# Convolution taps spread by TensorE, normalisation shared between two engines, and side work moved in an eight-core hybrid layer

## What was changed

1. The taps leave `rows` and become an input of their own, `taps_d`, one row of 1024 numbers that goes to one partition of `xs` as ACT's first transfer. PE multiplies a row of ones with it into two PSUM banks, and DVE multiplies `wx` by each bank into `wtap`. POOL's two products go. `conv_bias` is now issued by SP behind `rows`, on the same semaphore.
2. Groups 0 and 3 are normalised by ACT as x * lr + nm, with nm = -mean * lr made by DVE (`nmu`) and POOL (`nm`); DVE keeps groups 1 and 2.
3. The fillers are cut anew: per tile in `turn_rows`, some taken out, some put in between state products and output projections.
4. On POOL `sel_r` is made at the start, and the masking of M waits for the fourth `biased`. Copies for `after_half` and `after_half_r` go from DVE to ACT.
5. In attention ACT squares k ahead of copying it, PE makes half of the values later, and two score products become one, with the row and column factors multiplied beforehand (`rqk`).
6. Some semaphores are merged (`brow_made`, `gub_made`, `heads_zero`).

```diff
@@ hybrid_layer: SP, POOL @@
             sp.dma_start(rows[:, :], rows_d.partition_broadcast(P)).then_inc(row_in, 16)
+            sp.dma_start(conv_bias[:, :], bias_d[0:DI].partition_broadcast(P)).then_inc(row_in, 16)
...
+            link(pool.memset(sel_r[:, :, :].bitcast(F32), 0.0))
+            for at in (0, E):
+                ins = pool.affine_select(out=sel_r[:, :, :], in_=sel_r[:, :, :].bitcast(F32), compare_op=ALU.not_equal,
+                                         fill=1.0, base=-at, pattern=[[-1, E], [0, P]], channel_multiplier=1)
...
             power(lr[:, 0:4], lv[:, 0:4], 4, (ln_var, ln_rstd), 1)
+            def offsets(k, g):
+                pool.wait_ge(nmu_made, k + 1)
+                pool.wait_ge(ln_rstd, g + 1)
+                pool.tensor_tensor(nm[:, k, :], nmu[:, k, :], lr[:, 4 * g:4 * g + 4], ALU.mult).then_inc(nm_made, 1)
+            offsets(0, 0)
             power(lr[:, 4:8], lv[:, 4:8], 4, (ln_var, ln_rstd), 2)
-            pool.wait_ge(wx_in, 16)
-            pool.wait_ge(row_in, 16)
-            for half in range(2):
-                k = slice(half * TAPS // 2, (half + 1) * TAPS // 2)
-                pool.tensor_tensor(wtap[:, k, :], wx[:, :].unsqueeze(1).to_broadcast([P, TAPS // 2, DI]),
-                                   row("taps").rearrange("p (t c) -> p t c", t=TAPS)[:, k, :],
-                                   ALU.mult).then_inc(wtap_made, 1)
+            pool.wait_ge(row_in, 32)
...
+            offsets(1, 3)
...
+            pool.wait_ge(xb_ready, 4)
             for g in range(2):
                 pool.wait_ge(M_exp, g + 1)
@@ ACT @@
+            act.dma_start(taps_row, taps_d.unsqueeze(0)).then_inc(taps_in, 16)
             act.dma_start(cols[:, :], cols_d).then_inc(col_in, 16)
...
-            act.dma_start(conv_bias[:, :], bias_d[0:DI].partition_broadcast(P)).then_inc(cbias_in, 16)
...
+            def scaled(k, g):
+                act.wait_ge(nm_made, k + 1)
+                for i in range(4):
+                    t = 4 * g + i
+                    ins = act.activation(h[:, t, :], x[:, t, :], ACT.Identity, bias=nm[:, k, i:i + 1], scale=lr[:, t:t + 1])
+                ins.then_inc(h_scaled, 1)
+            scaled(0, 0)
             act.wait_ge(hT_psum, 1)
...
+            act.wait_ge(const_made, 2)
+            act.activation(after_half[0:CH, :], after[0:CH, :], ACT.Copy)
...
             softplus(HALVES, own_z, own_ln)
+            scaled(1, 3)
             rounded(2)
...
             act.wait_ge(k_psum, 1)
-            copy(kc[:, :], pT[1][:, 0:TOK], k_ready)
             act.activation(ksq[:, :, :, :], ..., ACT.Square).then_inc(sq_ready, 1)
+            copy(kc[:, :], pT[1][:, 0:TOK], k_ready)
@@ DVE @@
             stats(0)
             stats(1)
-            normalize(0)
+            dve.wait_ge(wx_in, 16)
+            for half in range(2):
+                k = slice(half * TAPS // 2, (half + 1) * TAPS // 2)
+                dve.wait_ge(taps_psum, half + 1)
+                dve.tensor_tensor(wtap[:, k, :], wx[:, :].unsqueeze(1).to_broadcast([P, TAPS // 2, DI]),
+                                  pX[half][:, :].rearrange("p (t c) -> p t c", t=TAPS // 2),
+                                  ALU.mult).then_inc(wtap_made, 1)
             normalize(1)
...
-            normalize(3)
-            dve.wait_ge(cbias_in, 16)
+            dve.wait_ge(row_in, 32)
             biased(0)
...
-            link(dve.tensor_tensor(sc[:, 0, ...], dot_bank..., rn[:, NOWN:, :]..., ALU.mult))
-            link(dve.tensor_tensor(sc[:, 1, ...], sc[:, 0, ...], rq..., ALU.mult))
+            link(dve.tensor_tensor(rqk[:, :, :, :], rn[:, NOWN:, :]..., rq[:, :, :]..., ALU.mult))
+            dve.wait_ge(head_psum, 2)
+            link(dve.tensor_tensor(sc[:, 1, ...], dot_bank..., rqk[:, :, :, :], ALU.mult))
@@ PE @@
             pe.wait_ge(const_made, 1)
+            pe.wait_ge(taps_in, 16)
+            for half in range(2):
+                c = slice(half * TAPS * DI // 2, (half + 1) * TAPS * DI // 2)
+                pe.matmul(pX[half][:, :], ones_r[0:1, :].bitcast(F32), taps_row[:, c], start=True,
+                          stop=True).then_inc(taps_psum, 1)
             pe.wait_ge(col_in, 16)
...
-            keep_busy(9, ident[:, :], ident[:, :])
             turn(0)
+            keep_busy(7, ident[:, :], ident[:, :])
             turn(1)
...
-            keep_busy(5, ident[:, :], ident[:, :])
+            keep_busy(4, ident[:, :], ident[:, :])
+            pe.wait_ge(wtap_made, 2)
...
             inter(0)
+            pe.wait_ge(xc_ready, LAST + 2)
+            keep_busy(3, WxT[:, HI, 0, 0:P], WxT[:, HI, 0, :], pX[0])
             state(1)
...
             project_y(0)
+            keep_busy(2, WxT[:, HI, 0, 0:P], WxT[:, HI, 0, :], pX[0])
             turn_y(1)
+            keep_busy(7, WxT[:, HI, 0, 0:P], WxT[:, HI, 0, :], pX[0])
             project_y(1)
             def turn_rows(n, busy):
-                keep_busy(busy, WxT[:, HI, 0, 0:P], WxT[:, HI, 0, :])
                 for t in range(NOWN):
+                    keep_busy(busy[t], WxT[:, HI, 0, 0:P], WxT[:, HI, 0, :])
                     pe.wait_ge(xn_ready, NOWN * n + t + 1)
...
-                turn_rows(2 * f, 14 if f == 0 else 21)
+                turn_rows(2 * f, (9, 5) if f == 0 else (10, 5))
...
                     if t:
-                        keep_busy(3, WxT[:, HI, 0, 0:P], WxT[:, HI, 0, :])
+                        keep_busy(1, WxT[:, HI, 0, 0:P], WxT[:, HI, 0, :])
...
-            turn_rows(1, 14)
+            turn_rows(1, (8, 5))
...
+            values((0, 1))
             pe.wait_ge(const_made, 3)
-            keep_busy(3, WxT[:, HI, 0, 0:P], WxT[:, HI, 0, :])
...
+            values((2, 3))
             for t in range(NOWN):
-                keep_busy(3, WxT[:, HI, 0, 0:P], WxT[:, HI, 0, :])
+                keep_busy((3, 4)[t], WxT[:, HI, 0, 0:P], WxT[:, HI, 0, :])
...
-            keep_busy(12, WxT[:, HI, 0, 0:P], WxT[:, HI, 0, :])
+            keep_busy(15, WxT[:, HI, 0, 0:P], WxT[:, HI, 0, :])
```

More of the change, by code:

```diff
@@ L429, in _ @@
                                    ALU.mult).then_inc(M_ready, 1)
-            link(pool.memset(sel_r[:, :, :].bitcast(F32), 0.0))
-            for at in (0, E):
-                ins = pool.affine_select(out=sel_r[:, :, :], in_=sel_r[:, :, :].bitcast(F32), compare_op=ALU.not_equal,
-                                         fill=1.0, base=-at, pattern=[[-1, E], [0, P]], channel_multiplier=1)
-                if at == 0:
-                    link(ins)
-            ins.then_inc(sel_made, 1)
             pool.wait_ge(xc_ready, OWN_PAIR + 1)
@@ L611, in _ @@
             act.wait_ge(vw_made, 1)
-            copy(brow[0:1, DI:], bias[:, DI:], late_hi)
+            copy(brow[0:1, DI:], bias[:, DI:], brow_hi)
             silu(4)
@@ L1104, in turn @@
             def turn(g):
-                pe.wait_ge(h_ready, g + 1)
+                if g in (0, 3):
+                    pe.wait_ge(h_scaled, g // 3 + 1)
+                else:
+                    pe.wait_ge(h_ready, g)
                 if g == 2:
@@ L1169, in gather, with keep_busy @@
                     ins.then_inc(z_done, 1)
-            def keep_busy(n, weights, rows):
+            def keep_busy(n, weights, rows, where=pZ[0]):
                 for _ in range(n):
-                    pe.matmul(pZ[0][:, 0:rows.shape[1]], weights, rows, start=True, stop=True)
+                    pe.matmul(where[:, 0:rows.shape[1]], weights, rows, start=True, stop=True)
             pe.wait_ge(const_made, 1)
+            pe.wait_ge(taps_in, 16)
[3 more added lines that the diff above has]
+                          stop=True).then_inc(taps_psum, 1)
             pe.wait_ge(col_in, 16)
@@ L1450, in _, with values @@
             pe.wait_ge(vw_made, 2)
-            for m in range(NB):
-                ins = pe.matmul(pX[0][:, m * DM:(m + 1) * DM], aT2[:, m, :, :].rearrange("p a l -> p (a l)"),
-                                attw[:, 2 * DM:3 * DM], start=False, stop=True, skip_group_check=True)
-            ins.then_inc(v_psum, 1)
+            def values(rows):
+                for m in rows:
+                    ins = pe.matmul(pX[0][:, m * DM:(m + 1) * DM], aT2[:, m, :, :].rearrange("p a l -> p (a l)"),
+                                    attw[:, 2 * DM:3 * DM], start=False, stop=True, skip_group_check=True)
+                ins.then_inc(v_psum, 1)
+            values((0, 1))
             pe.wait_ge(const_made, 3)
-            keep_busy(3, WxT[:, HI, 0, 0:P], WxT[:, HI, 0, :])
             pe.wait_ge(sq_ready, 1)
```

73 lines of the change are left out of this document (43 added, 30 removed).

## What the kernel has to compute

```python
h = _rms(hidden, g_in)                      # hidden is the layer norm of x
proj = h @ W_in.T                           # z, x, B, C, dt_raw
xc = conv_general_dilated(xt, conv_w, ...)  # 4 taps, each channel by itself
x = silu(transpose(xc + conv_b))
dt = dt_raw @ W_dt.T + b_dt ...             # softplus, cumulative sums, decays
states, inter, intra                        # chunked scan over 64 tokens
y = _rms((intra + inter + x_h * D) * silu(z), g_out)
x = x + residual + y @ W_out.T
x = x + ffn(layernorm(x))                   # softmax router, top 2 of 8 experts
x = x + attn(layernorm(x))                  # 16 heads, l2-normalised q and k
x = x + ffn(layernorm(x))
```

## Baseline

| What | us |
|---|---|
| median of 2 runs | 129.76 (129.75 to 129.76) |
| profiled execution | 128.5 |
| its span, slowest core (6) | 126.8 |
| spans of the eight cores | 120.9 to 126.8 |
| PE busy, core 6 | 109.6 (86%) |
| DVE busy | 75.8 (60%) |
| ACT busy | 51.1 (40%) |
| POOL busy | 35.3 (28%) |

### One profiled run, no edit

The page is one execution under the profiler, slowest core; times in us unless marked ns, Lnnn a source line. Parts: engine busy times, 40 slices in busy tenths (PEclk is TensorE's granted clock), DMA queues, the critical chain, the costliest instruction groups (busy, mean ns, idle before and its releaser), DMA issues. The chain is left out here.

```text
span 126.8 us, 2357 instructions; the slowest of 8 cores (120.9 to 126.8 us)
## 1 busy us (share of the span) xinstructions
PE 109.6 (86%) x898; PEld 101.8 (80%) x898; DVE 75.8 (60%) x224; ACT 51.1 (40%) x117; POOL 35.3 (28%) x66
## 2 busy tenths in 40 slices
PE   0099449998997999999999788999999999989982
PEld 0097349997996999899888587998899998889972
DVE  0276099799487463652456853589625672454981
ACT  2212169322561964122813433996043001039900
POOL 6042593597596004000600150012230000300110
PEclk9999977999999599999999999999999657999999
DMA  2834997000000000000000000000000000000001
GB/s 53 111 115 178 342 333 303 0 0 0 0 0 5 0 0 3 5 0 0 3 0 5 0 0 5 0 0 3 0 0 5 0 0 0 0 5 0 0 0 41
DMA packets 2253, 4.81 MB, mean 38 GB/s; under 512 B 409, under 2 KB 1089, under 8 KB 2114
## 3 DMA queue, kind: packets, MB, share of 16 engines
q1 hardware_dynamic: 1792, 4.43, 11.4%
q10 hardware_dynamic: 450, 0.23, 0.7%
HBM read 4.53 MB, written 0.13 MB: 37 GB/s over the span
## 5 line engine op out<-in xcount | busy, mean ns | idle before, releaser
L1096 PE MATMUL convA<-WxT,hT 128*128 128x256 f32 x84 | 13.9, 314 | 3.5 <-POOL hT L384 3.5
L1096 PEld LDWEIGHTS convA<-WxT,hT 128*128 128x128 f32 x84 | 12.2, 212 | 3.9 <-DVE hT L730 3.7
L350 POOL TENSOR_TENSOR lr<-lv,minus_half 128x1 f32<-128x1 f32 (+1 forms) x10 | 7.5, 750 | 26.5 <-DVE lv L915 19.2
L1174 PE MATMUL stateEven<-WxT 128*128 128x256 f32 x80 | 13.3, 314 | 0.0
L1174 PEld LDWEIGHTS stateEven<-WxT 128*128 128x128 f32 x80 | 11.4, 212 | 0.2
L464 POOL TENSOR_SCALAR xc<-xc 128x512 f32<-128x512 f32 x4 | 2.5, 613 | 20.7 <-ACT xc L643 20.7
L710 DVE BATCH_NORM_STATS2 bst<-x 128x6 f32<-128x128 f32 x16 | 3.5, 281 | 6.0 <-DMA x<-in_x 6.0
L568 ACT ACTIVATE xc<-xc 128x512 f32<-128x512 f32 x7 | 4.2, 625 | 7.0 <-DVE xc L757 7.0
L724 DVE TENSOR_SCALAR h<-x,mv,lr 128x128 f32<-128x128 f32 x16 | 6.7, 479 | 0.1
L983 DVE TENSOR_TENSOR xc<-xc,xs 128x512 f32<-128x512 f32 x8 | 6.5, 814 | 0.3
L843 DVE TENSOR_TENSOR xs<-xc,dec 128x512 f32<-128x512 f32 x6 | 4.1, 690 | 3.9 <-ACT xc L568 3.9
(11 more groups left out here) (314 smaller groups left out, 287.1 us busy)
## 6 DMA issues: line engine op xcount, KB each, us to landing
x<-in_x SPq DMA_DIRECT2D x4, 256.0 KB, 9.1
gu_raw<-in_gu SPq DMA_DIRECT2D x1, 1024.0 KB, 12.4
wzbc<-in_wzbc SPq DMA_DIRECT2D x1, 640.0 KB, 10.8
rows<-in_rows SPq DMA_DIRECT2D x1, 536.0 KB, 11.8
wdn<-in_dn SPq DMA_DIRECT2D x1, 512.0 KB, 11.8
attw<-in_att SPq DMA_DIRECT2D x1, 256.0 KB, 10.2
wx<-in_wx SPq DMA_DIRECT2D x1, 128.0 KB, 6.3
conv_bias<-in_bias ACTq DMA_DIRECT2D x1, 128.0 KB, 7.8
```

Source lines behind the costliest of these rows:

```text
L350: pool.tensor_tensor(dst, src, minus_half[:, 0:n], ALU.pow).then_inc(done[1], 1)
L1096: ins = pe.matmul(dst, left(a), right(b), start=start and n == 0, stop=stop and n == 2, skip_group_check=shared_bank)
L1174: pe.matmul(pZ[0][:, 0:rows.shape[1]], weights, rows, start=True, stop=True)
```

## On the chip

The edit saved 5.3% of the run time.

The kernel is faster: 122.05 us in the median (121.13 to 124.0) against 129.53 (127.81 to 130.84) for the kernel before on the same chip, a ratio of 0.947 with the 95% interval 0.941 to 0.952. Medians here are over all executions, while ratios and their intervals leave out the slow ones, in which the cores of one die ran over 1% longer at a lower clock than the other's or the whole took over 1.5% more than the fastest. The profiled execution took 121.47 us, its slowest core 119.7. The sum of the prediction had 119.7 for such an execution and 118.0 for that core. So this execution came out 1.8 above the sum, as the median did above the forecast of 120.3, and inside the range. But it came about in another way than the sum says, as the rows show.

A forecast was written before the change was run, and what follows sets the result against it. Bound: the head's late `rows` transfer and POOL's taps, plus PE waits, clock falls and the tail chain. Core 5 came to 118.5, core 6 to 117.3, slowest 118.0; plus 1.7 around it and half of 1.3, 120.3 us; range 117.5 to 125.0.

The forecast's parts named there:

- the price of the seven fillers: Head, ahead of the second transposes: seven calls at 0.45, 3.2 us, ending at 13.2; hidden at the faster clock.
- ACT's normalising: Head: the first group's four ACT operations, at most 0.3 us each, lie beside DVE's 1.36 and cost nothing.
- The taps: Head: row lands at 4.0 us, two PE matmuls take 3.6, two DVE products 1.36; POOL's 2.48 goes.
- rival 1: Head: the taps row lands late, at 6.3 us, convolution at 15.5, total 121.2 us; chance 0.10.
- The middle: Convolution to state stage: PE's waits of 0.9 for group 3 and 0.9 for `rest` go, together -1.8 us.
- rival 4: Middle: moving M's masking frees nothing; 0.9 and a clock fall of 1.5 remain, 122.7 us; chance 0.04.
- The fall at 38 us: Middle, behind the wait for `rest`: without a PE gap no clock fall expected there, 1.5 us gained on core 6.
- The tail: From the state products and first router on: fillers, router and attention changes sum to -1.4 us.
- The late fall: Core 6's third clock fall, late in the kernel: priced at 1.6 us and kept in the sum.
- Rival 2: Clock falls more often, at two places more on the slowest core: 123.3 us; chance 0.14.
- rival 3: Middle: the earlier start is given back as DVE or a transfer paces it; 1.9 us lost, 122.2; chance 0.10.
- Rival 5: Convolution: clock stays at 1.2 GHz as PE's earlier work is thinner; beyond 12 us slower by over 2%; chance 0.02.

The follow-up runs named there:

- e1: Changed kernel without the seven fillers between the head's first and second transposes: 121.13 us.
- e2: Changed kernel with six fillers ahead of the head's first transposes and two in place of seven behind them: 120.77 us.
- e12: Kernel of e11 with two more fillers ahead of the squares in attention: 118.9 us, ratio 0.928.
- e9: Changed kernel with taps again in the broadcast row and multiplied by POOL, `conv_bias` still behind `rows` on SP: 122.53 us, ratio 0.954.
- e3: Changed kernel without POOL's wait for the fourth biased pair, so M is masked as early as before: 122.23 us.
- e7: Kernel before with one line of the change, POOL's masking of M (and `sel_r` behind it) waiting for the fourth biased pair: 126.68 us, ratio 0.994.
- e6: Changed kernel with group 3 normalised by DVE again and M masked early again: 122.97 us, ratio 0.968.
- e4: Changed kernel with the fillers from the state products to the second router as before: 122.2 us.
- e5: Changed kernel with attention's old order: keys copied ahead of squaring, all values at once, three fillers ahead of the squares: 122.57 us, ratio 0.965.
- e10: Kernel before with only the change's attention order and its fillers: 127.88 us, ratio 0.994.
- e11: Changed kernel, head fillers moved: one behind the taps matmuls, seven ahead of first transposes, one between, two ahead of the convolution: 119.77 us, ratio 0.933.

## Afterwards

### Why the prediction came out as it did

**The step that failed is the price of the seven fillers**: "thus 13.2, 0.4 later than the second group is ready on core 5; at the faster clock it is hidden". It wasn't at the faster clock. On core 6 the sum turned the second group at 8.97 + 1.36 + 1.19 = 11.5 and had 1.8 us of work from there to the convolution, 13.3. Measured: turned at 14.06 (+2.5), and 4.1 us from there (+2.3), since the four transposes, the small products and the four fillers stand in one list on PE at the slow rate; 18.15 in all, 4.8 late. The sum priced the filler itself well (0.46 each against 0.45), and then left it out. What it missed is in the diff and in the earlier trace rows: nine fillers stood ahead of the first transposes before, from 6.57 to 10.66, and PE reached the faster rate in them, as the first transposes of core 6 before show beside the 1.08 us of the changed kernel:

```profile
10.49 0.60 PE L1091 MATMUL turnA<-ident,h 128*128 128x128 f32 x4
```

The change puts seven behind, so that PE idles 2.4 us ahead of the first transposes and meets them cold. e1, e2 and e12 show both halves of this. The mean start of the eight cores goes from 17.2 to 15.6 us by the place alone (e1), with 1.3 us of it lost again to the slow rate behind the start, and to 14.8 with the rate mended too (e12), where the starts are 13.5 to 15.6. The prediction asked for 12 to 15 on all cores, within 2.5 us of each other, and named a start later than 15.5 as a sign that it was wrong: all eight cores of the changed kernel start later than that, 2.9 us apart.

**ACT's normalising** was set at "at most 0.3 each", from a copy. It took 0.48, 1.65 for the four, and this is what PE waits for on all eight cores (2.4 to 3.7 us). The nearest row was one of four times the columns with one operand per partition, and says nothing of the part of the cost that does not shrink with the columns, nor of a second such operand. The Trainium skill, page ScalarE: Activation LUTs, section What ACT_TABLE_LOAD costs, gives 186 ns plus 0.833 per column, and 93 for each scale or bias per partition, which makes 0.48 us for this form, an estimate from the page. The trace agrees.

**The taps** were priced right and late: two matmuls at 1.84 and 1.91 us from start to start (3.6 for both forecast), two products of 0.69 and 0.68. The row landed at 3.48 on core 6 and by 2.7 on the other seven, not 4.0; rival 1 is out. The 2.0 us of fixed cost that the prediction takes from the Trainium skill stand in that section for a transfer issued by GpSimd; this one is issued by ACT, at 0.80, and landed 2.7 us later on core 6 and at most 1.9 later on the others. But e9 shows that nothing was to be gained by the taps' edit while the fillers stood where they do, and that the bound seen in the earlier trace rows probably had a second cause, `conv_bias` beside `rows`. The forecast had `conv_bias` only as 128 KB that SP's queue takes back.

**The middle** was to gain 1.8; on core 5, which had no fall there, it took 40.63 - 16.84 = 23.8 against 26.6, so 2.8. The masking gave 0.9 in the changed kernel (e3), with 0.9 forecast, and rival 4 falls. In the kernel before, the wait for `rest` had a second source, which the prediction put at nothing: `sel_r` on POOL, which the change moved to the start, and e7 with both out of the way gave 1.2 to 1.5. Group 3 on ACT gave 1.4 (e6), with 0.9 forecast; the wait removed was 0.9 before, but 1.6 in e6. The fall at 38 us is gone, as was said.

**The tail** was to gain 1.4. By e4 the fillers gave 1.3, with 1.0 forecast: second router 1.1, first 0.5, less 0.3 for the state products. Attention was to give 0.4. From the last projection to the end e4, which has attention as changed, takes 51.6 us and core 2 before 52.0, so it gave 0.4, of which 0.1 is the order (e5); the score product was not undone by itself. These steps were right in place and near in size.

**The late fall** was kept in the sum at 1.6, and it went. e5 and e10 show that attention's order does this; the prediction had priced that order at 0.1 for its path and had not asked what it does to the clock. That the total came out so close is luck, as two errors of opposite sign offset each other: on core 6, 4.8 us too little for the head against 2.4 too much behind it (101.6 against 117.3 - 13.3 = 104.0).

**The rivals.** Rival 2, more falls, is out: fewer came. So is rival 3, a start given back: the rest is the same within 0.7 us for starts from 15.6 to 18.5, and e11 and e12, with starts of 13.5 to 15.6, lengthen it by 0.5 at most where no late fall stands in it. Rival 5 had the right mechanism, PE slow because its work ahead of the convolution is thinner, at another place and a smaller price: with the place of the fillers it makes 2.4 us of the head in the mean (17.2 against 14.8) and part of one tile, not the middle.

What stays open: what makes the clock fall in attention. Two fillers at the squares and the order of the products both act on it, yet the old order in e5 has three fillers there and falls, and an earlier head brought it back on some cores (0 of 8 in the profile after, 2 of 8 in e2 and e11) with the same instructions. Also open is whether the taps by PE pay in the kernel of e12, where on core 7 data ends the last wait; that wasn't run.

### What to carry to other kernels

When fillers are moved, price them and all that follows them on the engine at the rate that the engine will have there, which depends on what it did before: look at the record lengths of the same operation in the profile, as the clock line may not show it. When a transfer seems to bound the start, ask first which other transfers run beside it. And when time is that of the slowest of eight cores, count the losses over all cores and runs: taking one of three falls out of the kernel before gave nothing that could be measured (e7, e10).

### What was not expected of the hardware

PE ran 15 convolution records in 2.02 or in 3.55 us while the page gave a granted clock of 1.00 for the whole of it. In e2 a core that idled 0.3 us ahead of its first transposes got the short ones and one that idled 0.6 did not; yet core 0 of the changed kernel got them behind 2.4 us of idle time, so these runs give no rule for it. A transfer of 128 KB to 128 partitions on ACT's queue stood beside one of 536 KB on SP's, and with it moved behind on SP's queue the large one landed some 3 us sooner (6.1 to 7.7 us after its issue against 7.2 to 11.8). DVE's normalisation, a product with scalars per partition, took 0.78 instead of 0.28 beside POOL's products. The Trainium skill, page SBUF — State Buffer, section Who interferes with whom, says that such an operation may contend with GpSimd; the row agrees.
